# Expert tiles in another order, the low parts of the weights on one engine, and other loads, seed and stores

**Profile.** The page is one execution under the profiler, slowest core; times in us unless marked ns, Lnnn a source line. Parts: engine busy times, 40 slices in busy tenths (PEclk is TensorE's granted clock), DMA queues, the critical chain, the costliest instruction groups (busy, mean ns, idle before and its releaser), DMA issues.

```text
span 941.1 us, 20456 instructions
## 1 busy us (share of the span) xinstructions
PE 872.7 (93%) x5882; PEld 732.2 (78%) x5882; DVE 531.3 (56%) x1367; ACT 537.6 (57%) x1063; POOL 398.6 (42%) x710
## 2 busy tenths in 40 slices
PE   6799999999973589999999999999999999999995
PEld 4577778777842378888888888888888888899995
DVE  2466666666649734536354545444466655677755
ACT  4365656666624646465656556464666666677750
POOL 3122222222217345454543535252555554578840
PEclk9999999999985779999999999999999999999999
DMA  8844454444203196252534243432223333355595
GB/s 286 266 153 151 151 152 153 149 158 162 83 1 134 57 394 221 91 179 91 171 99 146 102 135 112 136 107 74 89 90 107 100 109 102 124 179 162 160 296 192
DMA packets 97977, 137.01 MB, mean 146 GB/s; under 512 B 4066, under 2 KB 62562, under 8 KB 97634
## 3 DMA queue, kind: packets, MB, share of 16 engines
q1 hardware_dynamic: 97890, 136.00, 44.5%
HBM read 123.41 MB, written 8.39 MB: 140 GB/s over the span
## 4 chain that ended last, share of the span: by engine, by line
PE 63%; DVE 4%; issue 2%; ACT 0%; DVEq 0%; ACTq 0%
PE pair L1283 28%; PE pair L1256 27%; PE pair L1290 3%; PE pair L1265 3%; DVE x_rows L1346 1%; DVE bn L861 1%; DVE ret_q L852 1%; PE pair L83 1%; PE pair L749 0%; DVE pool_w L873 0%; DVEq L1056 0%; PE pair L741 0%; ACT ret_q L812 0%; DVE bn L865 0%; DVE x_all L856 0%
## 5 line engine op out<-in xcount | busy, mean ns | idle before, releaser
L1219 DVE TENSOR_TENSOR h_lo<-pair,h_hi 128x512 fp32r<-128x512 f32 (+1 forms) x224 | 132.2, 601 | 230.3 <-ACT pair L1155 226.4
L1045 POOL TENSOR_TENSOR wa_lo<-raw_a,wa_hi 128x1024 fp32r<-128x1024 f32 x54 | 136.9, 2535 | 211.1 <-ACT wa_hi L1127 211.1
L1154 ACT ACTIVATE h_hi<-pair 128x512 fp32r<-128x512 f32 (+1 forms) x224 | 118.6, 529 | 165.4 <-PE pair L1256 164.5
L1283 PE MATMUL pair<-h_hi,wb_hi 128*128 128x512 f32 (+1 forms) x448 | 160.4, 358 | 8.7 <-issue 8.7
L1256 PE MATMUL pair<-x_hi,wa_hi 128*128 128x512 f32 (+1 forms) x448 | 160.2, 357 | 0.0
L1256 PE MATMUL pair<-x_lo,wa_hi 128*128 128x512 f32 (+1 forms) x448 | 159.1, 355 | 0.0
L1283 PE MATMUL pair<-h_lo,wb_hi 128*128 128x512 f32 (+1 forms) x448 | 159.1, 355 | 0.0
L1256 PE MATMUL pair<-x_hi,wa_lo 128*128 128x512 f32 (+1 forms) x448 | 159.0, 355 | 0.0
L1283 PE MATMUL pair<-h_hi,wb_lo 128*128 128x512 f32 (+1 forms) x448 | 159.0, 355 | 0.0
L1155 ACT ACTIVATE pair<-pair 128x512 f32<-128x512 f32 (+1 forms) x224 | 118.0, 527 | 0.0
L1183 DVE SCALAR_TENSOR_TENSOR acc<-pair,slot_w,acc 128x64 f32 x408 | 90.6, 275 | 33.9 <-PE pair L1290 27.2
(11 more groups left out here) (203 smaller groups left out, 1388.6 us busy)
## 6 DMA issues: line engine op xcount, KB each, us to landing
acc<-in_ctx_dram SPq DMA_DIRECT2D x32, 1024.0 KB
raw_a<-in_L_ffn_Wa_dram SPq DMA_DIRECT2D x56, 512.0 KB, 3.6
raw_b<-in_L_ffn_Wb_dram SPq DMA_DIRECT2D x56, 512.0 KB, 3.9
own_a<-in_L_ffn_Wa_dram SPq DMA_DIRECT2D x16, 512.0 KB, 5.7
own_b<-in_L_ffn_Wb_dram SPq DMA_DIRECT2D x16, 512.0 KB, 6.6
x_all<-in_x_dram SPq DMA_DIRECT2D x8, 512.0 KB, 7.0
xnT<-in_ctx_dram SPq DMA_DIRECT2D x32, 128.0 KB
out_dram<-x_all SPq DMA_DIRECT2D x8, 512.0 KB, 3.0
```

The source lines that it names most:

```text
L1045: eng.tensor_tensor(part_of(k, wa_s[q][1], wb_s[q][1]), part_of(k, raw_a, raw_b), part_of(k, wa_s[q][0], wb_s[q][0]).bitcast(F32), ALU.sub ...
L1154: act.activation(h_s[fc % 4][0][:, 0:n], hidden, ACT.Gelu_apprx_tanh).then_inc(gelu_done, 1)
L1219: dve.tensor_tensor(lo, psH[fc % 4][:, 0:size(t) * T], hi.bitcast(F32), ALU.subtract).then_inc(h_lo, 1)
L1283: last = pe.matmul(psZ[r][dc][:, 0:n], wb_s[q][a][:, fc, dc * P:(dc + 1) * P], h_s[fc % 4][b][:, 0:n], start=(fc == 0 and k == 0), stop=(f ...
```

**Timings so far.**

- time, median of 3 (lowest to highest): 944.88 us (942.77 to 945.32)
- profiled execution: its own time, span: 943.0 us, 941.1 us
- busy over the span: PE, DVE, ACT, POOL: 93%, 56%, 57%, 42%
- first expert tile starts: 330.96 us
- a chain piece of six matmuls, up or down: B, M: 1.36 us, 0.72 us
- M tiles: PE busy in 800 to 900 us: 93.2 us of 100
- last product to the end of the span: from 922.9 us to 941.1 us
- granted clock, 340 to 930 us: 1.00

**Reference program.**

```python
def _L0_ffn_ref(x, W1, b1, W2, b2, Wa, Wb):      # x: (128, 32, 256), normalised
    pooled = x.mean(axis=1)
    h = jnp.tanh(pooled @ W1 + b1)
    logits = h @ W2 + b2
    probs = jax.nn.softmax(logits, axis=-1)
    top_p, top_i = jax.lax.top_k(probs, TOP_K)    # TOP_K = 3 of 8
    top_w = top_p / top_p.sum(axis=-1, keepdims=True)
    onehot = jax.nn.one_hot(top_i, N_ZONES, dtype=x.dtype)
    w = jnp.einsum('bk,bke->be', top_w, onehot)
    zone_outputs = jnp.zeros_like(x)
    for e in range(N_ZONES):
        z = jax.nn.gelu(x @ Wa[e]) @ Wb[e]        # 256 -> 1024 -> 256
        zone_outputs = zone_outputs + z * w[:, e, None, None]
    return x + zone_outputs
...
x = x + _L0_xattn_ref(_layernorm(x, axis=-1), ctx_1024, L0_xattn_Wq, L0_xattn_Wkv)
x = x + _L0_attn_ref(_layernorm(x, axis=-1), L0_attn_Wq, L0_attn_Wk, L0_attn_Wv)
x = x + _L0_ffn_ref(_layernorm(x, axis=-1), L0_ffn_W1, L0_ffn_b1, L0_ffn_W2, L0_ffn_b2, L0_ffn_Wa, L0_ffn_Wb)
```

**Change tried.** The order of the tiles goes from S, six BBS, seven B, nine M, S to one in which each M stands between two B (the numbers of B, M and S stay 19, 9 and 8). All low parts of weights are made by VectorE, the high and low parts at other eighths, and GpSimd only gathers. The quarters of the weights of the first two tiles are requested interleaved. The seed is sent before the expert weights, in two parts by columns. The slot weights are computed by VectorE after its gather, and multiplied by TensorE at the last eighth of the first tile. ScalarE rounds the first x after the third gelu. At the end rows are ordered by sequence: a partition is a sequence, so that it stores 4 KB in one piece instead of 1 KB, and the transposes read `acc` with a stride of 32 columns.

```diff
--- before.py
+++ after.py
@@ -30,7 +30,7 @@
 
 KINDS = "BMS"
 SIZE = dict(B=16, M=8, S=4)
-ORDER = "S" + "BBS" * 6 + "B" * 7 + "M" * 9 + "S"
+ORDER = "S" + "BBMBBMB" + "BMBS" * 7
 NUM = {k: ORDER.count(k) for k in KINDS}
 BASE = dict(B=0, M=NUM["B"] * SIZE["B"], S=NUM["B"] * SIZE["B"] + NUM["M"] * SIZE["M"])
 NSLOT = sum(NUM[k] * SIZE[k] for k in KINDS)
@@ -678,10 +678,10 @@
                                     "xn_copied", "pads_made", "x3_by_pool", "x3_by_dve", "eps_added"))
     m.x3_stored, m.acc_seeded = sem("x3_stored"), sem("acc_seeded")
     job_ready, mean_copied, h_done, hid_ready, lg_done, nmx_ready, ex_ready, picked_ready, pos_done, \
-        first_ready, first_done, hot_ready, wide_ready, w_done, col_done, v = (
+        first_ready, first_done, hot_ready, wide_ready, w_done, col_done, v, v_late = (
             sem("o_" + n) for n in ("job_ready", "mean_copied", "h_done", "hid_ready", "lg_done", "nmx_ready", "ex_ready",
                                     "picked_ready", "pos_done", "first_ready", "first_done", "hot_ready", "wide_ready",
-                                    "w_done", "col_done", "steps"))
+                                    "w_done", "col_done", "steps", "late_steps"))
     m.plan_ready, m.w_copied, m.xn_copied, m.w_done = sem("plan_ready"), sem("w_copied"), xn_copied, w_done
     m.xn_copies = 2 * NCH
 
@@ -689,7 +689,7 @@
     x_c, q_c = by_chunk(x_all), by_chunk(q_all)
     bn6_c, bn2_c, pool_c = (t[:, :, :].rearrange("p (j i) n -> p j i n", i=NCH) for t in (bn6, bn2, pool_w))
     x3_out_c = x3_out.rearrange("p (j i) d -> p j i d", i=NCH)
-    xnT_c = xnT[:, :, PAD:].rearrange("p c (j i n) -> p c j i n", j=C, i=NCH)
+    xnT_c, acc_c = (t[:, :, PAD:].rearrange("p c (j i n) -> p c j i n", j=C, i=NCH) for t in (xnT, m.acc))
     ON_DVE = (0, NCH // 2, NCH - 1)
 
     def wait_x3(eng, i):
@@ -722,14 +722,12 @@
         for i in range(NCH):
             wait_x3(sp, i)
             sp.dma_start(x3_out_c[:, :, i, :], x_c[:, :, i, :]).then_inc(m.x3_stored, 16)
+        sp.wait_ge(pads_made, 2)
+        for i0, i1 in ((0, NCH - 2), (NCH - 2, NCH)):
+            sp.wait_ge(xn_copied, 2 * i1)
+            for dc in range(DC):
+                sp.dma_start(acc_c[:, dc, :, i0:i1, :], xnT_c[:, dc, :, i0:i1, :]).then_inc(m.acc_seeded, 16)
         sp.wait_ge(m.x3_stored, 16 * NCH)
-        sp.wait_ge(xn_copied, 2 * NCH)
-
-    def seed(sp):
-
-        sp.wait_ge(pads_made, 2)
-        for dc in range(DC):
-            sp.dma_start(m.acc[:, dc, PAD:], xnT[:, dc, PAD:]).then_inc(m.acc_seeded, 16)
 
     def on_pe(pe):
         pe.wait_ge(m.decayed, 2)
@@ -957,6 +955,20 @@
                 dve.wait_ge(first_done, 1)
                 to_plan(m.plan_first, psFirst, FIRST)
 
+        dve.wait_ge(col_done, 1)
+        to_plan(m.plan, psCol, NSLOT)
+
+    def slot_values(dve):
+
+        n = [0]
+
+        def done(ins):
+
+            n[0] += 1
+            ins.then_inc(v_late, 1)
+            dve.wait_ge(v_late, n[0])
+
+        by_rank = lambda t: t.unsqueeze(1).to_broadcast([P, TOP, E])
         dve.wait_ge(ex_ready, 1)
         done(dve.tensor_tensor_reduce(out=share[:, :], in0=ex[:, :], in1=picked[:, :], scale=1.0, scalar=0.0,
                                       op0=ALU.mult, op1=ALU.add, accum_out=total[:, :]))
@@ -964,15 +976,13 @@
         done(dve.tensor_scalar(weight[:, :], share[:, :], inv[:, :], None, ALU.mult))
         done(dve.tensor_tensor(pick_weight[:, :, :], pick[:, :, :], by_rank(weight[:, :]), ALU.mult))
         done(dve.reduce_sum(weight_k[:, :], pick_weight[:, :, :], AX.X))
-        dve.wait_ge(col_done, 1)
-        to_plan(m.plan, psCol, NSLOT)
         for k in range(TOP):
             done(dve.tensor_scalar(wide[k][0][:, :], m.ones[:, :], weight_k[:, k:k + 1], None, ALU.mult))
             dve.scalar_tensor_tensor(out=wide[k][1][:, :], in0=m.ones[:, :], scalar=weight_k[:, k:k + 1],
                                      in1=wide[k][0][:, :].bitcast(F32), op0=ALU.mult, op1=ALU.subtract) \
                 .then_inc(wide_ready, 1)
 
-    return Stage(on_pool, on_sp, on_pe, on_act, on_dve, seed=seed, slot_weights=slot_weights, copy_weights=copy_weights)
+    return Stage(on_pool, on_sp, on_pe, on_act, on_dve, slot_values=slot_values, slot_weights=slot_weights, copy_weights=copy_weights)
 
 
 PIECES = SIZE["S"]
@@ -1007,6 +1017,7 @@
     psZ_both = [m.pairs[2], m.pairs[3]]
     TERMS = ((0, 0), (0, 1), (1, 0))
     PARTS = (0, 2, 1, 3)
+    HIGH_AT, LOW_AT, LOW_X_AT = (1, 3, 4, 5), (2, 4, 6, 7), 3
 
     w_in, w_hi, w_lo, own_in = ([sem(f"e_{n}{k}") for k in range(4)] for n in ("w_in", "w_hi", "w_lo", "own_in"))
     cols_ready, cols_rest, own_ready, x_hi, x_lo, added, up_done, gelu_done, h_lo, down_done = (
@@ -1065,33 +1076,38 @@
         return last
 
     def on_sp(sp):
-        def load(t):
+        def expert_of(t):
             plan, at = plan_of(sp, t)
-            e = sp.value_load(plan[1:2, ds(at, 1)], min_val=0, max_val=E - 1)
+            return sp.value_load(plan[1:2, ds(at, 1)], min_val=0, max_val=E - 1)
+
+        def load(t, e, k):
             w, s = wide_of(t), own_of(t)
+            if is_wide(t):
+                wait_for(sp, w_lo[k], w)
+                dst, landed = part_of(k, raw_a, raw_b), w_in[k]
+            else:
+                if s > 0:
+                    before = [u for u in range(t) if not is_wide(u)][-1]
+                    sp.wait_ge(down_done, downs(before))
+                dst, landed = part_of(k, own_a, own_b), own_in[k]
+            rows = wa[ds(e, 1), :, k * FF // 2:(k + 1) * FF // 2] if k < 2 else \
+                wb[ds(e, 1), (k - 2) * FF // 2:(k - 1) * FF // 2, :]
+            sp.dma_start(dst, rows.rearrange("e (c p) f -> p (e c) f", p=P)).then_inc(landed, 16)
+
+        own, first = expert_of(0), expert_of(1)
+        for t, e, k in ((0, own, 0), (0, own, 1), (0, own, 2), (1, first, 0), (0, own, 3), (1, first, 2), (1, first, 1),
+                        (1, first, 3)):
+            load(t, e, k)
+        for t in range(2, TILES):
+            e = expert_of(t)
             for k in PARTS:
-                if is_wide(t):
-                    wait_for(sp, w_lo[k], w)
-                    dst, landed = part_of(k, raw_a, raw_b), w_in[k]
-                else:
-                    if s > 0:
-                        before = [u for u in range(t) if not is_wide(u)][-1]
-                        sp.wait_ge(down_done, downs(before))
-                    dst, landed = part_of(k, own_a, own_b), own_in[k]
-                src = wa[ds(e, 1), :, k * FF // 2:(k + 1) * FF // 2] if k < 2 else \
-                    wb[ds(e, 1), (k - 2) * FF // 2:(k - 1) * FF // 2, :]
-                sp.dma_start(dst, src.rearrange("e (c p) f -> p (e c) f", p=P)).then_inc(landed, 16)
-
-        for t in range(TILES):
-            load(t)
-            if t == 1:
-                route.parts["seed"](sp)
+                load(t, e, k)
 
         last = WIDE[-1]
         sp.wait_ge(down_done, downs(WIDE[-2]))
         for i in range(4):
-            sp.dma_start(m.x3_back_rows[:, i * NG // 4 * D:(i + 1) * NG // 4 * D].rearrange("p (g d) -> p g d", d=D),
-                         x3_out[:, i * NG // 4:(i + 1) * NG // 4, :]).then_inc(m.x3_back[i], 16)
+            sp.dma_start(m.x3_back_rows[:, i * T // 4 * D:(i + 1) * T // 4 * D].rearrange("p (t d) -> p t d", d=D),
+                         x3_out[:, i * T // 4:(i + 1) * T // 4, :]).then_inc(m.x3_back[i], 16)
 
     def on_pool(pool):
         POOL = mybir.EngineType.Pool
@@ -1110,14 +1126,8 @@
         pool.wait_ge(m.xn_copied, m.xn_copies)
         gather_own(0)
         gather_wide(0, SIZE["B"] // 2)
-        for k in (2, 3):
-            lo_part(pool, 0, k)
         gather_wide(1, SIZE["B"])
         for w, t in enumerate(WIDE):
-            if w + 1 < len(WIDE):
-                set_free(pool, w + 1)
-                for k in PARTS[0:3]:
-                    lo_part(pool, w + 1, k)
             if t + 1 < TILES and not is_wide(t + 1):
                 gather_own(t + 1)
             if w + 2 < len(WIDE):
@@ -1154,12 +1164,15 @@
             act.activation(h_s[fc % 4][0][:, 0:n], hidden, ACT.Gelu_apprx_tanh).then_inc(gelu_done, 1)
             act.activation(hidden, hidden, ACT.Gelu_apprx_tanh).then_inc(gelu_done, 1)
 
-        high_x(0)
         for fc in range(FC):
             gelu_own(0, fc)
-            if fc >= 4:
-                high_w(0, PARTS[fc - 4])
+            if fc == 2:
+                high_x(0)
+            if fc in (5, 7):
+                high_w(0, PARTS[fc // 2 - 2])
         route.parts["copy_weights"](act)
+        for k in PARTS[2:]:
+            high_w(0, k)
         for t in range(1, TILES):
             if not is_wide(t):
                 for fc in range(FC):
@@ -1170,8 +1183,8 @@
                 gelu_wide(t, fc)
                 if w < len(WIDE) and fc == 2:
                     high_x(w)
-                if w < len(WIDE) and 3 <= fc < 7:
-                    high_w(w, PARTS[fc - 3])
```

(28 more changed lines are left out.)

**Effect.** The kernel now needs 0.77% more time.

The changed kernel takes 951.57 us (950.68 to 952.05) against 943.83 us for the kernel before: ratio 1.0077, 95% interval 1.0061 to 1.0092, slower by about 7.7 us. The spans of the two profiled executions are 950.0 and 941.1 us.

A forecast was written before the change was run, and what follows sets the result against it. It took TensorE to bound the expert stage, with VectorE overfull in tiles of 8 and pacing the end. Terms -8.7 + 11 - 1.5 + 1 - 2.5 = -0.7 us, leaning slightly lower, gave 943 us, range 934 to 952 us.

The forecast's parts named there:

- 11 us for the order: Nine tiles of 8, each between two of 16: VectorE's work falls behind, an estimated 1.2 us each, +11 us.
- -0.5 forecast: Start of the expert stage: -1.5 us for the first gelu's wait, +1 us for the seed ahead of the weights.
- -8.7 + 11 = 2.3: Tiles: -8.7 us for gaps in tiles of 8 and first wide tile, +11 us for VectorE falling behind.
- the 1 us for the early seed: Start of expert stage: the 4 MB seed, ahead in the same queue, may hold the first expert weights about 1 us.
- Tiles of 8 wait: Expert stage: TensorE idles 7.7 us there as shared subtractions delay h_lo; removal, with the first wide tile's gap, about -8.7 us.
- the list of VectorE's work (13.0 us): Tile of 8, 11.5 us on TensorE: 8 h_lo, 16 combines, one x_lo and four low parts take VectorE 13.0 us.
- This rival: Tiles of 8: gathers stretch subtractions to 1.8 us, stalls 2.3 us each, 953 us; no own chance, slower overall 0.30.
- the first gelu no longer waits: -1.5 us: Start of expert stage: rounding of x (1.06 us) leaves the front of the first gelu, awaited 1.50 us; -1.5 us.
- The stores in larger pieces shorten the end by 2.5 us: End: 4 KB pieces instead of 1 KB shorten only the last landing, 5.1 us, by an estimated 2.5 us.

**Why the prediction was wrong.**

The prediction gave 943 us, in sum no real change; measured were 951.57 us, 7.7 us slower than before. That is just inside the range of 934 to 952 us, but not for the reasons given.

**The main cause of the slower kernel is the new order of the tiles.** With the old order put back and all else as changed the kernel took 937.76 us, 13.8 us less, and 0.7% less than the kernel before (ratio 0.9934, 0.9911 to 0.9956). A tile of 8 lasts 11.5 us on TensorE. In this time VectorE must do the following. For a tile of 16 before it: 16 register loads (4.4 us, in no busy figure) and 16 additions. For a tile of 16 after it: an x_lo (the low part of the gathered columns) of 1.2 us. And in every case four low parts of weights of 1.2 us each and 8 h_lo. The mixed order puts all nine tiles of 8 between two of 16. With the register loads and 12 of the 16 additions taken out of these tiles the mixed order took 938.88 us, and TensorE did not wait from 345 us to its last expert product; with the loads alone taken out it took 949.29 us, with the additions alone 950.16 us. So it is the sum of VectorE's work in the short tile, and the order costs TensorE and ScalarE no more than about 1 us by itself (938.88 against 937.76 us). In a row, a tile of 8 has half the loads, half the additions and half the x_lo, and TensorE waits 1.7 us in all instead of 9.7.

**The prediction went wrong mostly elsewhere**, since it had allowed 11 us for the order. On the axis of the two profiles it missed 4.9 us at the start of the expert stage (-0.5 forecast, 4.4 later measured, the part ahead of the change left out), 2.6 us at the end (-2.5 against +0.1) and about 1.6 us in the tiles (-8.7 + 11 = 2.3 against 3.9). The largest failed step is the 1 us for the early seed, a size that no row had shown.

Step by step:

- *Tiles of 8 wait because VectorE's subtraction for the low parts, shared with GpSimd, takes 3.34 us; without GpSimd it takes 1.22, and 8.7 us go.* Right, where the order stays: with the old order and all else as changed the low parts took 1.2 us, and the gaps fell from 8.7 to 1.7 us. The Trainium skill, page "SBUF — State Buffer", section "SBUF: two separate sides", says that VectorE and GpSimd exclude each other on a shared pair of ports for a whole instruction, an operation of VectorE with two SBUF inputs among them when GpSimd's reads SBUF too. The traces agree: while GpSimd made three quarters of the low parts, VectorE's own subtractions of the weights took 1.22 us in the median, 1.85 in the mean and 3.36 at most. The 2.7 us of register loads were there too, but ran while that long subtraction was under way (902.1 to 904.8 us beside 902.4 to 905.7).
- *VectorE has more work in a tile of 8 than time; the excess costs 1.2 us in each, 11 us in all.* The mechanism was right, the size too small: taking the excess away gave 12.7 us, and the order costs 13.8. What failed is the list of VectorE's work (13.0 us), which was made from busy groups and so had no register loads. They put the stall at the first down product (1.0 us, in two tiles 1.35, and 0.23 us of slower first matmuls behind it), ahead of the middle of the tile, where it was forecast. There the changed kernel shows only 0.18 us, in a piece of 0.90 us in each of the nine tiles; in full the stall stood there only with the loads taken out.
- *If GpSimd's gathers stretch VectorE's subtractions to 1.8 us, the time is 953 us.* This rival came within 1.5 us of the measured time by luck: beside a gather the subtraction took 1.28 us in the mean (20 of them, at most 1.64), otherwise 1.22.
- *The early seed costs 1 us.* Wrong in size: TensorE waited 10.5 us for the first weights instead of 3.9. The four seed transfers were issued from 319.9 us on; from 322 us the DMA engines were full at about 290 GB/s, the first weight load landed 8.1 us after its issue against about 3.9, and its issue was 2.4 us later than the shift of the stage explains (330.54 against 326.94 us, 1.24 of it the shift). Of the 2.4 us, 1.8 are SyncE's two loads of an expert's number, 1.51 and 1.07 us instead of 0.48 and 0.28; the remaining 0.6 is not the seed's but comes from the interleaved requests, for which SyncE loads both numbers before the first request and not one. In the kernel before, the early seed alone made the wait 6.1 us and the time 3.6 us longer (ratio 1.0045, 1.0029 to 1.0061); the other 2.5 us came back in the first tile, 1.5 as the wait for its first gelu and 1.0 as matmuls that no longer ran at the granted clock 0.50. The Trainium skill, page "DMA: Bandwidth & Descriptors", section "Queues, rings and completion order", says that each DMA engine takes a ring's descriptors in order; the trace agrees with that, the weights issued behind the seed landing 8.1 us later while the engines were full.
- *And the early seed is not simply bad here.* Put back behind the first loads in the changed kernel it gave nothing (952.57 us), because the rounding of the next tile's first quarter, which had moved two eighths earlier, then waited 8.15 us for a load behind the seed (issue to landing 13.3 us), with a gelu behind it; TensorE lost 4.5 us of waiting and 1.6 us at the granted clock 0.50 behind it.
- *With the rounding of x moved behind the third gelu, the first gelu no longer waits: -1.5 us.* Right in that the wait of 1.50 us is gone; with the seed behind the first loads again, so that the weights came early (333.1 us), there was no such wait either. But together with the early seed it is no gain of its own: in the kernel before, the early seed alone, with the rounding in its old place, removed the same wait.
- *The stores in larger pieces shorten the end by 2.5 us.* Wrong: from the last expert product to the end 18.3 us passed against 18.2. The landing did get shorter, but less than forecast: 4.7 us from VectorE's last addition to the end against 6.1. And a tile of 16 now stands before the last tile, so VectorE ends its additions and loads 0.55 us later; TensorE stood idle 2.29 us against 1.73, the granted clock in the next stretch (935 to 940 us) was 0.69, and the transposes took 9.09 us instead of 7.21, so that VectorE waited for them. With the old order TensorE stood idle 1.73 us, the clock stayed at 1.00, the transposes with the same strided reads took 7.46 us, and the end was 0.6 us shorter than before.

On the profile's axis the changed kernel loses 7.8 us to the start of the first expert product (1.2 of it ahead of the change), gains 2.2 up to the first wide tile, its slot weights counted in both, loses 1.0 in the gaps, 1.6 in the nine later stalls, about 1.3 in pieces where sizes meet (1.39 and not 1.36 us, some 42 of them) and 0.1 at the end: 9.6 us, against 8.9 us between the spans. With the old order the span is 936.3 us, 4.8 less than before: 6.6 lost to the start of the first expert product, 2.3 gained up to the first wide tile, 7.0 in the gaps and 1.6 in the slower matmuls behind them, and 0.6 at the end.

What is left open: the moved rounding and slot weights, the other eighths for the low parts, and the single engine for the low parts were never tried one by one, so how these gains divide among them is not shown.

**What to carry to other kernels.**

Before short and long units of work are mixed, list what each helper engine must do during the short unit for its neighbours on both sides, and count the register loads, which no busy figure shows: idle time "issue" before an instruction with computed addresses is where they hide. A stall with two causes on one full engine hardly moves when one is taken away, so an experiment on it should also take both. A transfer of megabytes that is sent early delays the small urgent load behind it, and one that is sent late delays the next one; before choosing, look at what is issued behind it until it has landed (7 to 18 us for the seed here).

**What the runs showed of the hardware.**

- One load of column numbers took 1.1 us (median) on VectorE's queue and 0.21 us more for each register (two steps, 0.18 and 0.02), 4.4 us for 16 columns; VectorE computes nothing meanwhile beyond the operations already handed to it (in the first tile of 8 an h_lo and a subtraction, which ended 1.8 us after the load began). On SyncE a single load took 0.27 us (median), but 1.07 and 1.51 us while the DMA engines were full of the seed.
- The SBUF to SBUF copy of 4 MB, in pieces of 1 and 3 KB, ran at 285 to 301 GB/s with the DMA engines' share at 1.0. In the kernel before the same copy, in two transfers of long rows, filled most of the stretch from 340 to 348 us, which shows 408 to 434 GB/s; that the short pieces make the difference was not tried by itself. Loads of weights, queued ahead of the seed, ran at 367 to 376 GB/s (330 to 338 us before).
- The last eight stores of 512 KB landed in 3.9 us (median) in pieces of 4 KB and in 5.1 us in pieces of 1 KB.
- VectorE's subtraction of 128x1024 with both inputs in SBUF took 1.22 us by itself, up to 3.36 us beside GpSimd's subtractions of the same shape (2.5 to 2.8 us each in the mean), and 1.28 us in the mean beside GpSimd's gathers (copies of 0.29 us).
